# LoRA products over two sequences each: B gathered in another form, and the next tile's LoRA chain placed one chunk later

## The chip, the cores and the metric

The kernel runs on one NeuronCore of one Trainium2 chip. The metric is the device time of one execution in microseconds. A core has TensorE (PE in the profile), whose weight loads have a row of their own (PEld), VectorE (DVE), ScalarE (ACT), GpSimd (POOL) and SyncE (SP, which issues transfers). Each engine works through its own list of instructions in order. Engines wait for each other through semaphores.

## The reference, cut to what matters

```python
x = x + cond(x, ...)              # first block: a small net per session, masked by channel and length
gate = x @ W_gate.T + (x @ A_gate[i].T) @ B_gate[i].T * 0.5
up   = x @ W_up.T   + (x @ A_up[i].T)   @ B_up[i].T   * 0.5
act  = silu(gate) * up
down = act @ W_down.T + (act @ A_down[i].T) @ B_down[i].T * 0.5
x = x + down
```

x is 128 sequences of 32 rows and 512 columns, in float32. The inner width is 1376. Each sequence has an adapter index `i`, one of 16, and each adapter has rank 16. So the LoRA terms (those with A and B) differ from sequence to sequence, and the dense terms do not.

## The kernel before

**Numbers as halves.** Float32 accuracy is kept by writing each operand as a sum of two float16 numbers, high and low (`hi` and `lo`). A dense product is three float16 products: high by high, high by low, low by high. The scale of a tile depends on its largest element, so the maximum of x over all partitions has to be known before x is split, and the maximum of `act` before `act` is split. GpSimd finds these with an all-reduce over partitions (`all_x_max`, `all_act_max`).

**Tiles and chunks.** The rows are worked through in 16 tiles, numbered 0 to 15, of 256 rows, which is 8 sequences in two halves `s` of 128 rows (4 sequences). The inner width is cut into 11 chunks, 0 to 10, of 128. For one chunk `gate_up` (L1299) makes 24 products of 256 columns into one of two PSUM banks `gu_ps` (L1315: the x products, 4 blocks of 512 by 3 pairs of halves by gate and up), and then 8 LoRA products of 128 columns (L1327). ScalarE takes tanh of the gate (L764), VectorE makes `silu` (L1064) and `act` (L1067) and the chunk's maximum (L1054). Chunk c+2 may start on TensorE when `act` of chunk c is there, since there are two banks.

**The LoRA chain.** `lora_t` on TensorE (L1286, L1287) multiplies x by the gathered A of the 4 sequences of each half. VectorE masks the result (`t_parts`, L1037), so that each row keeps only the 16 ranks of its own sequence, and adds the parts for A high and A low (`tm`, L1044). TensorE transposes `tm` (`transpose_t`, L1296). ScalarE copies out the high half (`t_hi`, L754), VectorE the low half (`t_lo`, L1050). The stationary operand of a LoRA product is the gathered B: 128 partitions are 2 halves of B by 4 sequences by 16 ranks. A product covers 128 rows (4 sequences), and there are two for each, by the high and by the low half of `tT`.

**Order of the work.** Each engine's order is written out by hand in its block, in a function `step(t, ...)` for each tile. Here `n` is the next tile, and the first two chunks of a tile (`EARLY`) run at the end of the step of the tile ahead of it. A step on TensorE is: chunks 2 to 10 of t; after chunk 3 the first block's `hidden(n)`, after chunk 4 its `first_out(n)`, after chunk 9 `lora_t(n)`, after chunk 10 `transpose_t(n)`; chunks 0 and 1 of n; then `down(t)` (L1331). VectorE has in between `first_out(n, s)` (three operations over 512 columns each, L991 to L997) after chunks 4 and 5, `x_scale`, `x_lo`, `x_unscale` after chunk 6, and `lora_t(n)` after chunk 9. GpSimd gathers by indirect transfer (`gather`, L519): the rows of B from a table in HBM (`b_up_tab`, written once at the start), the session weights, and B_down; and it copies the A of each sequence (L556, L572). Ahead of each all-reduce that others wait for stands a spare one (`ready_all_reduce`, L578).

**The first tile.** While tile 0 runs, the weights are still being made ready: TensorE transposes them (L1243), ScalarE and VectorE split them (`hi_parts`, L689, and `lo_parts`, L983), a few groups behind each chunk (`prep_with`). The bank `x_ps` is lent to the first block of tile 1 for a while (`X_LENT`), so that transposes then have two banks in place of three.

## Time and profile before

| | |
|---|---|
| runs, median (lowest to highest) | 999.39 us (998.72 to 1001.07), 3 runs |
| profiled execution, its own time | 1000.37 us |
| its span | 998.6 us |
| mean granted TensorE clock | 0.989 |
| PE busy | 944.5 us, 95% of the span |
| PEld, DVE, ACT, POOL busy | 712.6, 545.0, 288.4, 246.1 us |
| L1315, x products | 4224, chain share 42% |
| L1337, products with W_down | 1056, chain share 23% |
| L1327, LoRA products | 1408, chain share 7% |

The span runs from the first to the last instruction. A busy PE is counted by modelled ends of pipelined matmuls, so the length of one matmul there is longer than its share of a stream. The chain is the work that ended last, followed back through what each piece waited for; in it a matmul counts with its share of the stream.

### The profile page before, as it was taken

The page shows a single profiled execution, that of the slowest core. Times are in us where ns is not written, and L with a number is a line of the kernel's source. Part 1 is how long each engine was busy: PE and PEld are TensorE (multiplying, and loading weights), DVE is VectorE, ACT ScalarE, POOL GpSimd, SP SyncE. Part 2 cuts the span into 40 slices and gives each one's busy share as a digit, 9 for nine tenths or more (in the row PEclk, how much of TensorE's full clock was granted, in tenths as well). Part 3 has the DMA queues.
Part 4 walks back from the last instruction along what each step waited for, and adds up shares of the span by engine and source line. Part 5 has one row for each costly group of instructions (what it writes and reads, how often), then busy time and mean ns, then how long its engine had stood idle before and what let it go on. Part 6 is the DMA issues. An engine that isn't in the chain of part 4 may idle for free.

```text
span 998.6 us, 21735 instructions
## 1 busy us (share of the span) xinstructions
PE 944.5 (95%) x8600; PEld 712.6 (71%) x8600; DVE 545.0 (55%) x1227; ACT 288.4 (29%) x513; POOL 246.1 (25%) x480
## 2 busy tenths in 40 slices
PE   2787789999999999999999999999999999999998
PEld 2555675868777696868777686868687786868684
DVE  5876674645546273646546372746465463736343
ACT  3754452323223131323222231213232231312211
POOL 1220025132231414032321414040323214140110
PEclk9999899999999999999999999999999999999999
DMA  9850323121031313021111313031211213131000
GB/s 215 320 169 1 135 80 119 29 78 48 18 108 25 112 23 114 22 83 54 56 60 26 111 25 113 22 114 23 82 54 34 83 25 112 25 111 23 28 7 22
DMA packets 61984, 72.58 MB, mean 73 GB/s; under 512 B 39729, under 2 KB 43002, under 8 KB 61882
## 3 DMA queue, kind: packets, MB, share of 16 engines
q1 hardware_dynamic: 54186, 42.86, 14.7%
q0 software_dynamic: 7168, 28.32, 8.6%
q8 instruction: 68, 1.11, 0.5%
q14 instruction: 34, 0.28, 0.1%
q10 hardware_dynamic: 528, 0.00, 0.0%
HBM read 50.98 MB, written 11.80 MB: 63 GB/s over the span
## 4 chain that ended last, share of the span: by engine, by line
PE 85%; DVE 6%; ACT 3%; issue 3%; DMA 3%; SPq 1%; POOL 0%; ACTq 0%; DVEq 0%; POOLq 0%
PE gu_ps L1315 42%; PE d_ps L1337 23%; PE gu_ps L1327 7%; PE o_ps L1371 2%; DMA xT<-x_split_late 2%; PE h_ps L1270 2%; PE h_ps L1260 2%; PE d_ps L1342 1%; PE h_ps L1286 1%; DVE sq_own L931 1%; PE o_ps L1372 1%; PE d_ps L1243 1%; DMA b_gu<-b_up_tab,idx 1%; PE h_ps L1296 1%; PE h_ps L1287 1%
## 5 line engine op out<-in xcount | busy, mean ns | idle before, releaser
L1315 PE MATMUL gu_ps<-xT,w_gu 128*128 128x256 f16 x4224 | 495.1, 274 | 0.5 <-DVE w_gu L983 0.5
L1315 PEld LDWEIGHTS gu_ps<-xT,w_gu 128*128 128x128 f16 x4224 | 408.4, 98 | 77.0 <-issue 22.3
L1337 PE MATMUL d_ps<-dn,act_t 128*128 128x512 f16 x1056 | 240.1, 381 | 2.0 <-DVE dn L983 2.0
L764 ACT ACTIVATE th<-gu_ps,u_gu 128x256 f32<-128x256 f32 x176 | 81.1, 469 | 433.8 <-PE gu_ps L1327 433.7
L1337 PEld LDWEIGHTS d_ps<-dn,act_t 128*128 128x128 f16 x1056 | 101.9, 98 | 117.6 <-ACT dn L689 2.2
L1064 DVE SCALAR_TENSOR_TENSOR silu<-th,gu_ps 128x256 f32<-128x256 f32 x176 | 73.4, 417 | 187.0 <-ACT th L764 185.0
L1327 PE MATMUL gu_ps<-tT,b_gu 128*128 128x128 f16 x1408 | 107.4, 219 | 2.1 <-DMA b_gu<-b_up_tab,idx 2.1
L1327 PEld LDWEIGHTS gu_ps<-tT,b_gu 128*128 128x128 f16 x1408 | 93.3, 98 | 6.3 <-issue 2.3
L1067 DVE SCALAR_TENSOR_TENSOR act<-gu_ps,u_gu,silu 128x256 f32<-128x256 f32 x176 | 85.2, 484 | 6.2
L1105 DVE SCALAR_TENSOR_TENSOR o_tile<-d_ps,a_exp,x 128x512 f32<-128x512 f32 x32 | 24.0, 750 | 102.3 <-PE d_ps L1342 102.3
L1054 DVE TENSOR_REDUCE a_max<-act 128x1 f32<-128x256 f32 x176 | 73.1, 415 | 3.3
L1084 DVE SCALAR_TENSOR_TENSOR act_t<-act,a_exp,act_t 128x512 f16<-128x512 f32 x96 | 60.7, 701 | 12.9 <-ACT act_t L772 12.9
L772 ACT ACTIVATE act_t<-act,a_exp 128x512 f16<-128x512 f32 x96 | 57.2, 674 | 35.6 <-DVE a_exp L1078 35.6
L589 POOL PARTITION_ALL_REDUCE a_max<-a_max x16 | 5.6, 351 | 239.7 <-DVE a_max L1073 239.7
L572 POOL COPY ad_g<-dn 128x352 f16 x128 | 58.7, 481 | 24.3 <-DVE bd_out L983 12.8
L519 POOL DMA_INDIRECT bd_g<-b_dn_tab,idx x32 | 31.4, 981 | 98.3 <-PE d_ps L1342 86.3
L556 POOL COPY ag_g<-a_gu 128x256 f16 x128 | 45.7, 401 | 4.9 <-issue 4.8
L777 ACT ACTIVATE tdT<-o_ps 128x256 f16<-128x256 f32 x16 | 6.1, 384 | 128.3 <-PE o_ps L1380 128.3
L519 POOL DMA_INDIRECT w_sess_g<-in_L_cond_W_sess,idx x32 | 37.1, 1158 | 18.5 <-POOL idx L515 13.7
L537 POOL TENSOR_TENSOR w_masked<-w_sess_g,cols 128x64 f32<-128x64 f32 x30 | 9.6, 333 | 109.0 <-issue 109.0
L519 POOL DMA_INDIRECT b_gu<-b_up_tab,idx x32 | 34.0, 1063 | 8.1 <-issue 8.1
L1089 DVE TENSOR_TENSOR td_parts<-o_ps,lora_mask_dn 128x256 f32<-128x256 f32 x16 | 6.8, 425 | 48.4 <-PE o_ps L1372 48.4
(196 smaller groups left out, 921.5 us busy)
## 6 DMA issues: line engine op xcount, KB each, us to landing
x<-in_x SPq DMA_DIRECT2D x32, 256.0 KB, 4.3
out<-o_tile SPq DMA_DIRECT2D x32, 256.0 KB, 2.6
b_up_tab<-bg_out SPq DMA_DIRECT2D x8, 352.0 KB, 3.0
wgu_st<-in_L_cond_W_down SPq DMA_DIRECT2D x2, 1376.0 KB, 7.1
wgu_st<-in_L_cond_W_gate SPq DMA_DIRECT2D x1, 2560.0 KB, 11.9
wgu_st<-in_L_cond_W_up SPq DMA_DIRECT2D x1, 2560.0 KB, 11.3
dn<-in_L_cond_A_down SPq DMA_DIRECT2D x1, 1376.0 KB, 6.4
w_gu<-in_L_cond_B_gate SPq DMA_DIRECT2D x2, 640.0 KB
```

Source lines behind the costliest of these rows:

```text
L519: nc.gpsimd.indirect_dma_start(dst, None, table, bass.IndirectOffsetOnAxis(ap=idx[t.par][:, s, column:column + 1].bitcast(U32), axis=0)).t ...
L556: nc.gpsimd.tensor_copy(ag_g[b // BPS][:, :, b % BPS, :], table[:, :, bass.ds(a * RANK, RANK)]).then_inc(ag_ready, 1)
L572: nc.gpsimd.tensor_copy(ad_g[b // BPS][:, :, b % BPS, :], table[:, :, bass.ds(a * RANK, RANK)]).then_inc(ad_ready, 1)
L764: nc.scalar.activation(th[:, (t.par + c) % 2, :], gu_ps[(t.par + c) % 2][:, 0, :], ACT.Tanh, scale=u_gu[t.par][:, 0:1].bitcast(F32)).then_ ...
L772: nc.scalar.activation(act_t[:, 0, c, :], act[:, c, :], ACT.Copy, scale=a_exp[:, 2:3].bitcast(F32)).then_inc(acthi_ready, 1)
L1054: nc.vector.tensor_reduce(a_max[:, c:c + 1], act[:, c, :], AX_X, ALU.max, apply_absolute_value=True).then_inc(amax_part, 1)
L1064: nc.vector.scalar_tensor_tensor(silu[:, k, :], th[:, k, :], 1.0, gu_ps[k][:, 0, :], ALU.add, ALU.mult).then_inc(silu_ready, 1)
L1067: nc.vector.scalar_tensor_tensor(act[:, c, :], gu_ps[k][:, 1, :], u_gu[t.par][:, 1:2].bitcast(F32), silu[:, k, :], ALU.mult, ALU.mult).the ...
L1084: nc.vector.scalar_tensor_tensor(act_t[:, 1, c, :], act[:, c, :], a_exp[:, 2:3].bitcast(F32), act_t[:, 0, c, :], ALU.mult, ALU.subtract).t ...
L1315: nc.tensor.matmul(bank[:, g, :], w_gu[:, h, i, columns(g)], xT[t.par][:, j, h, :], start=g + h + k == 0, stop=False)
L1327: mm = nc.tensor.matmul(bank[:, g, s * P:(s + 1) * P], b_gu[t.par][s][:, columns(g)], tT[t.par][:, j, g, s * P:(s + 1) * P], start=False, ...
L1337: nc.tensor.matmul(d_ps[s][:, :], act_t[:, i, c, s * P:(s + 1) * P], w_dn[:, c, j, :], start=first and k == 0, stop=False)
```

## The change

B is gathered by pairs of sequences. A gathered tile has 4 copies of 2 sequences by 16 ranks on its 128 partitions: high and low of B, each for the high and for the low half of `tT`. `tT` holds its high half on those partitions where the new column `t_is_low` is 0 and its low half where it is -1. So one product takes the place of two, over 64 rows (2 sequences) and not 128: there are still 8 LoRA products for each chunk, of 64 columns. For each tile 8 gathers replace 2, since there are 2 halves by 2 pairs by 2 pieces of the width: piece 0 has chunks 0 to 4, piece 1 chunks 5 to 10. The buffers are no longer doubled by tile parity: piece 0 of the next tile is gathered when chunk 4 of this tile is done, piece 1 at the start of the tile's own step. On GpSimd `all_x_max(n)` stands directly behind the gathers of piece 0, ahead of the copies of A_down, and each all-reduce has its own spare one. On VectorE the masked parts are added up first (`t_sum`). `lora_t(n)` moves behind chunk 10, `transpose_t(n)` behind the x products of the next tile's chunk 0, and that chunk's LoRA products behind the x products of chunk 1. In the first tile the second `first_out` moves from chunk 5 to between the groups of chunk 4, the lent bank comes back after chunk 3's groups, and the scales of A_down and B_down are made one chunk earlier.

```diff
+B_CHUNKS = [5, FC - 5]
+B_WIDTH = [n * P for n in B_CHUNKS]
+PPS = BPS // 2
...
-        X_LENT = (at[FIRST_WITH], at[FIRST_WITH + 3])
+        X_LENT = (at[FIRST_WITH], at[FIRST_WITH + 1])
+        TAIL_AFTER = at[FIRST_WITH + 1] + 2
...
-        SCALE_DN_AB_WITH, SCALE_DN_W_WITH = 4, 8
+        SCALE_DN_AB_WITH, SCALE_DN_W_WITH = 3, 8
...
+            for q in range(PPS):
+                nc.gpsimd.iota(pair_sel_i[:, q, :].rearrange("b (d k n) -> b d k n", d=4, n=RANK), [[0, 4], [1, 2], [0, RANK]],
+                               base=2 * q, channel_multiplier=-1).then_inc(s_iota, 1)
...
-            def gather_b_gu(t):
+            def gather_b_gu(t, k):
                 pool.wait_ge(idx_ready, t.n + 1)
 
-                if not isinstance(t.n, int) or t.n > 0:
-                    pool.wait_ge(gu_psum, FC * (t.n - 1))
+                if t.n > 0:
+                    pool.wait_ge(gu_psum, FC * (t.n - 1) + (B_CHUNKS[0] if k == 0 else FC))
                 for s in range(SPT):
-                    gather(b_gu[t.par][s][:, :], b_up_tab, t, s, 1, bg_loaded[t.par])
+                    for q in range(PPS):
+                        gather(b_gu[k][s][q][:, :, :].rearrange("p g n -> p (g n)"), b_up_tab[k], t, s, 2 + q, bg_loaded[k])
...
+                    gather_b_gu(t, 1)
                     if has_next:
                         masked_weights(t.next())
-                        gather_b_gu(t.next())
                         gather_a_gu(t.next())
                     gather_bd(t)
+                    readied = READIED_FIRST + 2 * t.n - 1
+                    if has_next:
+                        ready_all_reduce(readied)
+                        gather_b_gu(t.next(), 0)
+                        all_x_max(t.next())
                     gather_ad(t)
-                    ready_all_reduce(READIED_FIRST + t.n)
-                    if has_next:
-                        all_x_max(t.next())
+                    ready_all_reduce(readied + (1 if has_next else 0))
                     all_act_max(t)
...
-                nc.scalar.activation(tT[t.par][:, 0, :, :].rearrange("p g (s n) -> p s g n", s=SPT), tT_ps,
+                nc.scalar.activation(t_high[:, :, :, :], tT_ps,
...
+                        if c == FIRST_WITH + 1:
+                            hi_parts(prep_with[c][0], TAIL_AFTER)
+                            first_out(n, 1)
+                            hi_parts(TAIL_AFTER, prep_with[c][1])
+                        else:
+                            hi_parts(*prep_with[c])
...
+                if has_next:
+                    t_hi(n)
...
+                nc.vector.tensor_tensor(t_sum[:, :, :, :], t_parts[:, :, 0, :, :], t_parts[:, :, 1, :, :], ALU.add
+                                        ).then_inc(tsum_ready, 1)
+                dve.wait_ge(tsum_ready, t.n + 1)
                 for s in range(SPT):
-                    nc.vector.tensor_tensor(tm[:, s, :, :, :], bc(t_parts[:, s, 0, :, :], 2, 2), bc(t_parts[:, s, 1, :, :], 2, 2),
+                    pairs = [t_sum[:, s, :, q * 2 * RANK:(q + 1) * 2 * RANK] for q in range(PPS)]
+                    nc.vector.tensor_tensor(tm[:, s, :, :, :], bc(pairs[0], 2, 4), bc(pairs[1], 2, 4),
                                             ALU.add).then_inc(tm_ready, 1)
             def t_lo(t):
                 dve.wait_ge(thi_ready, t.n + 1)
-                at = [tT[t.par][:, k, :, :].rearrange("p g (s n) -> p s g n", s=SPT) for k in range(2)]
-                nc.vector.tensor_tensor(at[1], tT_ps, at[0], ALU.subtract).then_inc(tlo_ready, 1)
+                nc.vector.scalar_tensor_tensor(tT[t.par][:, :, :, :], t_high[:, :, :, :], t_is_low[:, 0:1], tT_ps, ALU.mult, ALU.add
+                                               ).then_inc(tlo_ready, 1)
...
                 act_max_own(t)
                 if has_next:
+                    lora_t(n)
+                act_scale(t)
+                if has_next:
                     t_lo(n)
-                act_scale(t)
                 if is_first(t):
...
+                gate_up_x(t, c)
+                if before_lora is not None:
+                    before_lora()
+                gate_up_lora(t, c)
+
+            def gate_up_x(t, c):
...
+            def gate_up_lora(t, c):
+                bank = gu_ps[(t.par + c) % 2]
                 if c == 0:
-                    pe.wait_ge(thi_ready, t.n + 1)
                     pe.wait_ge(tlo_ready, t.n + 1)
-                    pe.wait_ge(bg_loaded[t.par], 16 * SPT * (t.pair + 1))
+                    pe.wait_ge(bg_loaded[0], 16 * SPT * PPS * (t.n + 1))
+                if c == B_CHUNKS[0]:
+                    pe.wait_ge(bg_loaded[1], 16 * SPT * PPS * (t.n + 1))
+                k = int(c >= B_CHUNKS[0])
+                at = (c - k * B_CHUNKS[0]) * P
 
                 for g in range(2):
                     for s in range(SPT):
-                        for j in range(2):
-                            mm = nc.tensor.matmul(bank[:, g, s * P:(s + 1) * P], b_gu[t.par][s][:, columns(g)],
-                                                  tT[t.par][:, j, g, s * P:(s + 1) * P], start=False, stop=g + s + j == 3)
+                        for q in range(PPS):
+                            tok = slice(q * 2 * ROWS, (q + 1) * 2 * ROWS)
+                            mm = nc.tensor.matmul(bank[:, g, s * P:(s + 1) * P][:, tok], b_gu[k][s][q][:, g, at:at + P],
+                                                  tT[t.par][:, s, g, tok], start=False, stop=g + s + q == 3)
                 mm.then_inc(gu_psum, 1)
...
-                             9: [lambda: lora_t(n)],
-                             10: [lambda: transpose_t(n)]}
+                             10: [lambda: lora_t(n)]}
                 for c in range(EARLY, FC):
                     gate_up(t, c)
                     for do in extra.get(c, ()):
@@ -1421,7 +1481,11 @@
                         prep_transposes(*prep_with[c])
                 if has_next:
                     for c in range(EARLY):
-                        gate_up(n, c)
+                        gate_up_x(n, c)
+                        if c == 0:
+                            transpose_t(n)
+                    for c in range(EARLY):
+                        gate_up_lora(n, c)
                         if is_first(t):
                             prep_transposes(*prep_with[FC + c])
                 down(t, has_next)
```

The first place is TensorE at the end of a step, from chunk 10 of tile 6 to the product with W_down. `gu_ps<-xT` rows are x products, `gu_ps<-tT` rows LoRA products, `h_ps<-ident,tm` the transposes. Before:

```order
L1287 MATMUL h_ps<-ag_g,xT 128x128
L1315 MATMUL gu_ps<-xT,w_gu 128x256 x24
L1327 MATMUL gu_ps<-tT,b_gu 128x128 x8
L1296 MATMUL h_ps<-ident,tm 128x128 x4
L1315 MATMUL gu_ps<-xT,w_gu 128x256 x24
L1327 MATMUL gu_ps<-tT,b_gu 128x128 x8
L1315 MATMUL gu_ps<-xT,w_gu 128x256 x24
L1327 MATMUL gu_ps<-tT,b_gu 128x128 x8
L1337 MATMUL d_ps<-dn,act_t 128x512 x22
```

And of the change, from the last of the 16 products of `lora_t`, which now follow chunk 10:

```order
L1337 MATMUL h_ps<-ag_g,xT 128x128
L1371 MATMUL gu_ps<-xT,w_gu 128x256 x24
L1346 MATMUL h_ps<-ident,tm 128x128 x4
L1371 MATMUL gu_ps<-xT,w_gu 128x256 x24
L1388 MATMUL gu_ps<-tT,b_gu 128x64 x16
L1398 MATMUL d_ps<-dn,act_t 128x512 x22
```

Behind `lora_t` TensorE now has one chunk's x products ahead of the transposes, where it had all of chunk 10, and the LoRA products of chunks 0 and 1 stand together.

The second place is VectorE at the same point, from the end of chunk 10 to the first split of `act`. Before:

```order
L1054 TENSOR_REDUCE a_max<-act 128x1
L1073 TENSOR_REDUCE a_max<-a_max 128x1
L1050 TENSOR_TENSOR tT<-h_ps,tT 128x2x2x128
L1007 TENSOR_SCALAR a_exp<-a_max 128x1
L1009 TENSOR_SCALAR a_exp<-a_exp 128x1
L1012 TENSOR_SCALAR a_exp<-a_exp 128x1
L1078 TENSOR_SCALAR a_exp<-a_exp,ku 128x1
L1084 SCALAR_TENSOR_TENSOR act_t<-act,a_exp,act_t 128x512 x5
```

And of the change:

```order
L1093 TENSOR_REDUCE a_max<-act 128x1
L1112 TENSOR_REDUCE a_max<-a_max 128x1
L1072 TENSOR_TENSOR t_parts<-h_ps,lora_mask_gu 128x512
L1078 TENSOR_TENSOR t_sum<-t_parts 128x256
L1083 TENSOR_TENSOR tm<-t_sum 128x256 x2
L1042 TENSOR_SCALAR a_exp<-a_max 128x1
L1044 TENSOR_SCALAR a_exp<-a_exp 128x1
L1047 TENSOR_SCALAR a_exp<-a_exp 128x1
L1117 TENSOR_SCALAR a_exp<-a_exp,ku 128x1
L1088 SCALAR_TENSOR_TENSOR tT<-t_high,t_is_low,h_ps 128x512
L1123 SCALAR_TENSOR_TENSOR act_t<-act,a_exp,act_t 128x512 x5
```

The masking and adding, which stood behind chunk 9, now stand behind chunk 10's maximum, with one operation more, and the low half of `tT` comes behind the scale of `act`.

## Rows read from the trace of the kernel before

**Rows 1.** Stretches: length, busy us (instructions) of PE, PEld, DVE, ACT, POOL; PEclk, DMA share, GB/s.

```profile
447.60:502.75 55.15, 55.15 (x522) 41.81 (x521) 29.51 (x67) 14.42 (x27) 14.87 (x29) 1.00 0.20 62
462.85:471.44 8.59, 8.59 (x91) 7.74 (x89) 7.43 (x19) 2.71 (x5) 0.35 (x1) 1.00 0.13 29
102.10:107.20 5.10, 5.10 (x26) 3.61 (x24) 1.08 (x2) 0.69 (x1) 0.00 (x0) 0.51 0.01 3
```

**Rows 2.** Chain that ended last, in tile 6: start us, length us, what.

```profile
447.76 2.62 PE gu_ps L1315 x24
450.38 0.45 PE gu_ps L1327 x8
```

**Rows 3.** The same chain, in the product with A_down.

```profile
490.54 0.06 PE o_ps L1371
490.60 0.03 PE o_ps L1372
```

**Rows 4.** Timeline of TensorE's weight loads there: start us, length us, engine, line, what.

```profile
490.44 0.10 PEld L1371 LDWEIGHTS o_ps<-ad_g,act_t 128*128 128x128 f16 x1
490.46 0.10 PEld L1372 LDWEIGHTS o_ps<-ad_g,act_t 128*128 128x128 f16 x1
```

**Rows 5.** Timeline of TensorE, tile 6, same columns; [idle before <-releaser].

```profile
457.50 0.61 PE L1327 MATMUL gu_ps<-tT,b_gu 128*128 128x128 f16 x8
...
475.90 2.78 PE L1315 MATMUL gu_ps<-xT,w_gu 128*128 128x256 f16 x24
...
478.97 0.61 PE L1296 MATMUL h_ps<-ident,tm 128*128 128x128 f32 x4
```

**Rows 6.** Timeline of TensorE's weight loads at chunk 9 of tile 6.

```profile
471.50 0.11 PEld L1315 LDWEIGHTS gu_ps<-xT,w_gu 128*128 128x128 f16 x2 [0.17 <-DVE act L1067]
```

**Rows 7.** Timeline of VectorE, chunks 5 to 7 of tile 6.

```profile
462.85 0.42 DVE L1064 SCALAR_TENSOR_TENSOR silu<-th,gu_ps 128x256 f32<-128x256 f32 x1 [0.37 <-ACT th L764]
...
470.96 0.48 DVE L1067 SCALAR_TENSOR_TENSOR act<-gu_ps,u_gu,silu 128x256 f32<-128x256 f32 x1
```

**Rows 8.** Timeline of VectorE, chunks 9 and 10 of tile 6.

```profile
476.14 0.68 DVE L1037 TENSOR_TENSOR t_parts<-h_ps,lora_mask_gu 128x512 f32<-128x512 f32 x1
...
476.86 0.76 DVE L1044 TENSOR_TENSOR tm<-t_parts 128x256 f32<-128x256 f32 x2
...
481.11 0.17 DVE L1073 TENSOR_REDUCE a_max<-a_max 128x1 f32<-128x11 f32 x1
...
481.19 0.68 DVE L1050 TENSOR_TENSOR tT<-h_ps,tT 128x512 f16<-128x512 f32 x1
```

**Rows 9.** Timeline of ScalarE at chunk 10 of tile 6.

```profile
479.17 0.47 ACT L764 ACTIVATE th<-gu_ps,u_gu 128x256 f32<-128x256 f32 x1 [3.91 <-PE gu_ps L1327]
479.61 0.60 ACT L754 ACTIVATE tT<-h_ps 128x512 f16<-128x512 f32 x1
```

**Rows 10.** Timeline of GpSimd, tile 6.

```profile
448.56 0.98 POOL L519 DMA_INDIRECT bd_g<-b_dn_tab,idx  x1 [5.36 <-PE d_ps L1342]
...
461.19 0.48 POOL L578 PARTITION_ALL_REDUCE idle_max<-idle_max  x1 [5.80 <-issue]
...
466.30 0.35 POOL L583 PARTITION_ALL_REDUCE x_max<-x_max  x1 [4.63 <-DVE x_max L1002]
...
494.76 0.94 POOL L519 DMA_INDIRECT b_gu<-b_up_tab,idx  x1 [0.30 <-issue]
```

**Rows 11.** Waits of TensorE: who waited for whom, total us, times, longest us.

```profile
PE h_ps L1286 <- DMA xT<-x_split_late: 1.6, 4, 0.7
```

**Rows 12.** Timeline of TensorE, the first tile.

```profile
101.27 1.09 PE L1243 MATMUL d_ps<-ident,wgu_st 128*128 128x128 f32 x4 [4.30 <-DVE w_gu L983]
...
112.42 0.63 PE L1243 MATMUL d_ps<-ident,dn 128*128 128x128 f32 x4 [3.73 <-DVE w_gu L983]
```

**Rows 13.** Timeline of the start: TensorE and GpSimd.

```profile
8.24 0.25 POOL L506 IOTA sel_i<- 4x128 int32 x1
...
12.14 0.47 PE L1211 MATMUL o_ps<-ids4f,sel 4*128 4x32 f32 x2
```

More of the change, by code:

```diff
@@ L198, in cond_resid_kernel @@
         prep.close()
+        b_gu = [None, [[sb(f"b_gu_1{s}{q}", [P, 2, B_WIDTH[1]], F16) for q in range(PPS)] for s in range(SPT)]]
         act_t = sb("act_t", [P, 2, FC, TOK], F16)
-        b_gu = [None, [sb(f"b_gu_1{s}", [P, 2 * FP], F16) for s in range(SPT)]]
         o_tile = [sb(f"o_tile_{s}", [P, H], F32) for s in range(SPT)]
@@ L213, in cond_resid_kernel @@
         g_more_late = sb("g_more_late", [P, 2, H], F32)
-        sb("rest_of_w_down", [P, 2304], F32)
-        tm = sb("tm", [P, SPT, 2, 2, BPS * RANK], F32)
+        sb("rest_of_w_down", [P, 2048], F32)
+        tm = sb("tm", [P, SPT, 2, BPS, PPS * RANK], F32)
+        t_sum = sb("t_sum", [P, SPT, 2, BPS * RANK], F32)
         th = sb("th", [P, 2, TOK], F32)
@@ L220, in cond_resid_kernel @@
         act = sb("act", [P, FC, TOK], F32)
-        b_gu[0] = [sb(f"b_gu_0{s}", [P, 2 * FP], F16) for s in range(SPT)]
+        b_gu[0] = [[sb(f"b_gu_0{s}{q}", [P, 2, B_WIDTH[0]], F16) for q in range(PPS)] for s in range(SPT)]
         xT = [sb(f"xT_{p}", [P, 2, HC, TOK], F16) for p in range(2)]
@@ L232, in cond_resid_kernel @@
         t_parts = sb("t_parts", [P, SPT, 2, 2, BPS * RANK], F32)
-        tT = [sb(f"tT_{p}", [P, 2, 2, TOK], F16) for p in range(2)]
+        t_high = sb("t_high", [P, SPT, 2, P], F16)
+        tT = [sb(f"tT_{p}", [P, SPT, 2, P], F16) for p in range(2)]
         junk = [xT[1][:, :, :, :].rearrange("p t c n -> p (t c n)").bitcast(BF16),
@@ L273, in cond_resid_kernel @@
         ws_loaded = [sem(f"w_sess_gathered_{p}") for p in range(2)]
-        bg_loaded = [sem(f"b_gu_gathered_{p}") for p in range(2)]
+        bg_loaded = [sem(f"b_gu_gathered_{k}") for k in range(2)]
         bd_loaded = sem("b_dn_gathered")
@@ L457, in _ @@
                     sp.wait_ge(s_plo, done)
-                    for t in range(2):
-                        sp.dma_start(b_up_tab[t * AR + h * P:t * AR + (h + 1) * P, g * FP:(g + 1) * FP],
-                                     bg_out[:, h, t, g * FP:(g + 1) * FP]).then_inc(s_up_out, 16)
+                    for k in range(2):
+                        store_b_up(k, g, h)
             for s in range(SPT):
@@ L619, in _ @@
             pool.wait_ge(s_up_out, 16 * 4 * SPT)
-            gather_b_gu(first)
+            gather_b_gu(first, 0)
             def first_step(t):
@@ L671, in step @@
                     pool.wait_ge(bd_loaded, 16 * SPT * (t.n + 1))
-                    pool.wait_ge(bg_loaded[t.par], 16 * SPT * (t.pair + 1))
+                    for k in range(2):
+                        pool.wait_ge(bg_loaded[k], 16 * SPT * PPS * (t.n + 1))
                     pool.wait_ge(x1_ready, SPT * (t.n + 1))
@@ L1158, in step @@
                              FIRST_WITH + 2: [lambda: first_out(n, 1), lambda: x_max_own(n)],
-                             6: [lambda: x_scale(n), lambda: x_lo(n, 0), lambda: x_lo(n, 1), lambda: x_unscale(n)],
-                             9: [lambda: lora_t(n)]}
+                             6: [lambda: x_scale(n), lambda: x_lo(n, 0), lambda: x_lo(n, 1), lambda: x_unscale(n)]}
+                    if is_first(t):
+                        del extra[FIRST_WITH + 2]
                 for c in range(EARLY, FC):
```

71 lines of the change are left out of this document (45 added, 26 removed).

## The prediction, made before the changed kernel was run

> **What bounds the kernel now.** I read the clock first, then the chain that ended last, then one steady tile on the timeline, engine by engine. In tile 6, from one chunk 2 to the next, TensorE has work in all of the 55.15 us, at the full granted clock of 1.00, while VectorE is busy 29.51, GpSimd 14.87 and ScalarE 14.42 us [rows 1]. So a steady tile costs what TensorE's stream costs, and the reader is to see what a chunk is made of: 2.62 us of x products and 0.45 us for 8 LoRA products [rows 2], which is 0.056 us for one of 128 columns. Tiles 1 to 14 have this form. Two places are less slack than the 29.51 us suggest. From `silu` of chunk 5 at 462.85 to the end of `act` of chunk 7 at 470.96 + 0.48 = 471.44 [rows 7], VectorE is busy 7.43 of 8.59 us [rows 1], the rest being a wait for ScalarE's split of x and hand-overs. And chunk 9, which needs `act` of chunk 7, waited 0.17 us for it and starts at 471.50 [rows 6]. VectorE's chain is therefore already even with TensorE there. In the first tile the picture is another one: stands of 4.30 and 3.73 us for VectorE's `lo_parts` (`w_gu`, L983) [rows 12], and between them a chunk 5 that takes 5.1 us at a granted clock of 0.51, the lower of the two levels [rows 1].
>
> **The LoRA products.** The number stays 8 for each chunk, each with a load of 128 weight columns, and the columns halve from 128 to 64. The trace has this form: in the product with A_down, products of 128 and of 64 columns alternate, and the chain gives 0.06 and 0.03 us [rows 3]; half of 0.056 is 0.028, and I take 0.029. The question is whether the load can keep up. The loads there start at 490.44 and 490.46 [rows 4], the shortest distance between two loads of 128 columns that the trace has, but every second one has 0.06. So the bounds are 0.029 (each product paced by its columns), 0.043 (the mean of such a pair, if only the mean of the loads is sustained) and 0.056 (no gain). I take 0.029, since in the pairs each product already goes at the pace of its own columns. A chunk then saves 8 x (0.056 - 0.029) = 0.21 us.
>
> The Trainium skill (TensorE: Matmul & The Clock Gate, Back-to-back issue gap) says that in a stream of loads and products both set the distance, and gives about 81 ns for products of 128 columns; if loads set the pace, halving the columns would save nothing. By that page this term would be 0 and the whole sum 997, as in the first rival below. The trace has 0.056 us where the page has 0.081, so the measurement decides against the figure, and leaves the rule itself open for eight products of 64 columns in a row.
>
> **Which chunks count.** The first block's work hangs on the end of chunk 4, which is at 457.50 + 0.45 = 457.95 [rows 5]. Chunks 2 to 4 are bound by TensorE: 3 x 0.21. Chunk 5 ends 0.21 earlier, and `silu` of chunk 5 follows tanh, so VectorE's chain of 8.59 us starts 0.21 earlier, and it has not a single operation less. Chunk 9 starts behind it. Chunks 6, 7 and 8 therefore save nothing: TensorE stands at chunk 9 for about 0.17 + 3 x 0.21 = 0.80 us in place of 0.17. Behind it chunks 9, 10 and the next tile's 0 and 1 count again. That is 8 chunks, 8 x 0.21 = 1.69 us before rounding.
>
> **The moved chain.** Before, `lora_t` ran from the end of chunk 9 at 471.50 + 2.62 + 0.45 = 474.57 to 475.90, so 1.33 us [rows 5, 6], and VectorE's part hid under chunk 10. Now count from the end of chunk 10 (478.97 in the trace, where the transposes start [rows 5]). TensorE needs 1.33 + 2.62 = 3.95 us for `lora_t` and chunk 0 over x. VectorE finishes chunk 10's own maximum at 481.11 + 0.17, that is 2.31 later; the next operation starts at 2.22 [rows 8]. Then come `t_parts`, 0.72 to the next start, the new `t_sum` at about 0.46 (a float32 operation of 256 columns, estimated from the pair of `tm`, 0.76 for two, and a hand-over), and the two `tm`, 0.76 [rows 8]: 4.16. So the transposes wait about 0.26, and 0.31 with the first load exposed. This is where the stall goes, and next in line is `tT`: `t_hi` starts 0.64 behind the transposes and takes 0.60 [rows 5, 9], the new `t_lo` about 0.68 as the old one [rows 8], so `tT` is there at about 6.2, and TensorE gets to the LoRA products at 7.3. They do not wait; without chunk 1's x products ahead of them they would, by 1.5. On ScalarE `t_hi` now waits for the transposes and `act_hi` is queued behind it, starting at about 5.4, while `down` starts at 7.8; its first pair is ready at about 6.1. On VectorE `act_lo` starts at 6.2 and has until 12 or later. Both are free.
>
> A steady tile saves 1.69 - 0.31 = 1.38 us; 14 of them 19.3 us. Tile 15 has no next tile and no first block, so its chunks 2 to 10 save 9 x 0.21 = 1.9 us.
>
> **Transfers and GpSimd.** In 4 tiles `lora_t` waited for transposed x, 1.6 us in all, 0.7 at most [rows 11]. It now comes a chunk later, so these go: 1.6 us. Eight gathers in place of two, at a distance of about 1.3 us (0.94 and 0.30 to the next [rows 10]), add 8 us to GpSimd's 14.87 of 55.15, and double the bytes. Piece 0 of the next tile stands ahead of `all_x_max`. The spare all-reduce takes 5.80 us of set-up [rows 10]; it now follows the gathers of B_down, which begin at 448.56, 0.8 after the chunk 2 that follows `down` (2.6 for two) [rows 2, 10], and so ends about 0.8 + 2.6 + 5.8 + 0.5 = 9.7 us behind that start. Chunk 4 ends at about the same time (457.95 is 10.3 behind the start, less 0.6). Four gathers take 5.2 us, so GpSimd is free at about 5.6 behind chunk 4, and x's maximum was asked of it at 466.30, 8.3 behind chunk 4 [rows 5, 10]. A reserve of 2.7 us hides them; without it each microsecond late stops VectorE in `x_scale`, and then chunk 9. Set-up comes only in the change from the masking of the session weights to an all-reduce, and the order of the change has one such place in a tile, as before. Piece 1 is asked for about 25 us ahead of chunk 5. Both are counted at nothing.
>
> **The first tile.** The start gets two iotas (0.20 from start to start, 0.25 long [rows 13]), two small products (a pair of such passes 0.47 long [rows 13], 0.29 to the next) and some short VectorE operations, all on the way to the tables: an estimate of 1.5 us later. Then the stand of 3.73 us [rows 12] goes, as the second `first_out` no longer stands ahead of those `lo_parts` and there are three banks; that of 4.30 loses about 1.9, since the third group then waits for ScalarE's copy alone; chunk 5 runs less long at the lower clock, about half of the 5.1 - 3.1 = 2.0 [rows 1]; three chunks save 0.6. Against that, VectorE's chain of `tm` stands behind three `lo_parts`, and two batches of transposes come together behind chunk 1, an estimate of 2 us. The sum is -3.7 - 1.9 - 1.0 - 0.6 + 1.5 + 2 = -3.7; with the shift of later waits I take -5, with bounds of 0 and -8.
>
> **The sum.** 19.3 + 1.9 + 1.6 + 5 = 27.8 us off the profiled execution's 1000.37: 972.6. The median of the runs is 1.0 lower, 999.39, so 971.6, say 972. With the bounds of the first tile and 0.1 us either way for each tile's stands, the likeliest case reaches from 966 to 978.
>
> **The rivals.** 1. The loads hold the pace. At 0.043 a chunk saves 0.10, a tile 0.83 - 0.31 = 0.52, and in all 7.3 + 0.9 + 1.6 + 5 = 14.8: 985. At 0.056 a tile loses the 0.31 of the transposes, 4.3 in all, and keeps 6.6 elsewhere: 997. For it speaks that no eight such products stand in a row in the trace; against it that the pairs go at the pace of their columns [rows 3, 4]. 2. VectorE's chain is not the limit (its maxima overlap more than I think, or the operations are shorter without TensorE at its heels). Then all 11 chunks count and the 0.17 goes: 2.32 + 0.17 - 0.31 = 2.18 a tile, 30.5 + 1.9 + 1.6 + 5 = 39.0: 960. Against it: the 7.43 of 8.59 us busy [rows 1]. 3. Slower: the clock. TensorE gets two new stands in each tile, 0.80 at chunk 9 and 0.31 at the transposes. If the granted clock falls there as in the first tile, where a chunk took 5.1 for 3.1 us [rows 1], one such chunk for each tile costs 2.0 x 14 = 28 and takes back all, and two give 1028. It decides from a stand somewhere between 0.17, behind which tile 6 kept 1.00 [rows 1, 6], and 4.30, behind which chunk 5 had 0.51 [rows 1, 12]. I hold 0.80 to be too short, but it is unproven; 1010 stands for the case.
>
> **How the numbers follow.** The likeliest case has 0.60, the loads at 0.043 or so 0.12 (978 to 990) and at 0.056 0.08 (990 to 1000), VectorE not the limit 0.09, the clock 0.07, and 0.04 go to something late on GpSimd or in the first tile that eats the gain. The range from 960 to 986 holds the first case, most of the second and most of the fourth, 0.8. Within 0.2% is 997.4 to 1001.4, about what a measurement of this kernel can tell from no change: a third of the 0.056 case and some of the last ones, 0.05. Slower is 0.07 for the clock and 0.01 of the rest. Faster is 0.87.
>
> **What the profile would show.** Right: LoRA products (L1388) with 0.23 to 0.24 us for 8 in the chain; a period of 53.8 us for a steady tile; a wait of weight loads for `act` of about 0.8 us at chunk 9; a wait of the transposes for `tm` of about 0.3; no wait for transposed x; PEclk 1.00 in steady tiles; `x_max` on GpSimd waiting for VectorE and not the reverse. Wrong: 0.3 us or more for 8 LoRA products, no stand at chunk 9, a PEclk under 1.00 behind one, or a wait for `b_gu`.

## The result, and the profile after

| | before | after |
|---|---|---|
| runs, median (lowest to highest) | 999.49 us (998.72 to 1001.07), 4 runs | 973.62 us (972.30 to 973.98), 4 runs |
| profiled execution, its own time | 1000.37 us | 973.49 us |
| its span | 998.6 us | 971.7 us |
| mean granted TensorE clock | 0.989 | 0.993 |

The ratio of the times is 0.9737, with a 95% interval from 0.972 to 0.9754. The change gains 25.9 us where the prediction had 27.8. Four parts make up the 26.9 us of the span, but for rounding. The first tile, up to chunk 2 of tile 1, ends 7.2 us earlier (170.07 before, 162.84 after). Tiles 1 to 14, from there to chunk 2 of tile 15, are 16.6 shorter (774.9 and 758.3). Chunks 2 to 10 of tile 15 are 1.9 shorter (27.6 and 25.7). The last store ends 3.3 us behind the start of VectorE's last operation, where it was 4.4; no step of the prediction has this part, and why it is shorter is not shown (it is 3.7 in run 3 below, a kernel without the change).

First the stretches of the profile after, with the columns of [rows 1]: tile 6 from chunk 2 to chunk 2, VectorE's chain from `silu` of chunk 5 to `act` of chunk 7, and chunk 5 of the first tile.

```profile
433.93:488.06 54.13, 53.01 (x523) 39.58 (x521) 30.19 (x68) 14.32 (x27) 21.92 (x36) 1.00 0.31 90
448.16:457.10 8.94, 8.02 (x92) 7.14 (x89) 7.78 (x19) 3.19 (x6) 5.35 (x10) 1.00 0.47 133
101.10:103.90 2.80, 2.80 (x33) 2.53 (x31) 2.70 (x5) 0.69 (x1) 0.00 (x0) 1.00 0.02 6
```

A steady tile takes 54.13 us where it took 55.15, so it saves 1.02 and not 1.38. TensorE now has 53.01 us of work in it: 1.1 us are stands, which before were none. VectorE's chain, which was to stay at 8.59 us, takes 8.94. The clock stays at 1.00.

The chain that ended last, in tile 6:

```profile
436.55 0.23 PE gu_ps L1388 x8
...
470.40 0.47 PE gu_ps L1388 x16
```

Eight LoRA products take 0.23 us in place of the 0.45 of [rows 2], and the 16 of chunks 0 and 1 take twice that: 0.029 us for one.

The timeline of TensorE's weight loads at chunk 9 and at the transposes of tile 6; the first row answers to [rows 6]:

```profile
457.16 0.88 PEld L1371 LDWEIGHTS gu_ps<-xT,w_gu 128*128 128x128 f16 x9 [1.11 <-DVE act L1106]
...
467.12 0.42 PEld L1346 LDWEIGHTS h_ps<-ident,tm 128*128 128x128 f32 x4 [0.41 <-DVE tm L1083]
```

The loads of chunk 9 wait 1.11 us for `act` of chunk 7 (forecast 0.80), and those of the transposes 0.41 for `tm`. The products of chunk 9 themselves stand 0.99 us. Now VectorE, chunks 5 to 7 and the end of chunk 10, which answers to [rows 7, 8]:

```profile
453.87 1.75 DVE L1066 SCALAR_TENSOR_TENSOR x_split_late<-x,x_exp,x_split_late 128x512 f16<-128x512 f32 x2 [0.85 <-ACT x_split_late L772]
...
456.62 0.48 DVE L1106 SCALAR_TENSOR_TENSOR act<-gu_ps,u_gu,silu 128x256 f32<-128x256 f32 x1
...
465.10 0.68 DVE L1072 TENSOR_TENSOR t_parts<-h_ps,lora_mask_gu 128x512 f32<-128x512 f32 x1
465.82 0.45 DVE L1078 TENSOR_TENSOR t_sum<-t_parts 128x256 f32<-128x256 f32 x1
466.30 0.76 DVE L1083 TENSOR_TENSOR tm<-t_sum 128x256 f32<-128x256 f32 x2
```

`t_sum` and `tm` take what was estimated. But the pair of `x_lo` (L1066) takes 1.75 us. In the same place of the kernel before it took 1.41:

```profile
468.55 1.41 DVE L1031 SCALAR_TENSOR_TENSOR x_split_late<-x,x_exp,x_split_late 128x512 f16<-128x512 f32 x2 [0.85 <-ACT x_split_late L749]
```

What runs beside it after the change is on GpSimd:

```profile
443.28 0.38 POOL L596 PARTITION_ALL_REDUCE idle_max<-idle_max  x1 [6.10 <-issue]
...
448.62 0.95 POOL L536 DMA_INDIRECT b_gu<-b_up_tab,idx  x1 [0.30 <-issue]
451.62 0.36 POOL L601 PARTITION_ALL_REDUCE x_max<-x_max  x1 [2.06 <-DVE x_max L1037]
452.37 0.48 POOL L590 COPY ad_g<-dn 128x352 f16 x1 [0.40 <-issue]
...
454.40 2.54 POOL L590 COPY ad_g<-dn 128x352 f16 x4 [0.20 <-issue]
457.55 0.48 POOL L590 COPY ad_g<-dn 128x352 f16 x1 [0.60 <-issue]
```

The gathers of piece 0 are done in time, and x's maximum waits for VectorE with 2.06 us to spare (forecast 2.7). Behind it now come the copies of A_down's parts, from 452.37 to 458.0, over the whole pair of `x_lo`. In the kernel before they followed the gathers of B_down and were over at 455.4, 7 us ahead of the chain's start at 462.85:

```profile
450.79 2.26 POOL L572 COPY ad_g<-dn 128x352 f16 x5
...
454.91 0.48 POOL L572 COPY ad_g<-dn 128x352 f16 x1 [0.51 <-issue]
```

Over the whole kernel (line, engine, operation, count; busy us, mean ns of one; idle before), first before and then after:

```profile
L1031 DVE SCALAR_TENSOR_TENSOR x_split_late<-x,x_exp,x_split_late 128x512 f16<-128x512 f32 x28 | 19.8, 748 | 11.9 <-ACT x_split_late L749 11.9
L1066 DVE SCALAR_TENSOR_TENSOR x_split_late<-x,x_exp,x_split_late 128x512 f16<-128x512 f32 x28 | 24.5, 913 | 11.9 <-ACT x_split_late L772 11.9
```

So one `x_lo` went from 748 to 913 ns.

The first tile, TensorE. The first row is chunk 4; the next two show the wait that answers to the 4.30 of [rows 12] and the chunk 5 that follows; the last two are the transposes of `tm` and chunk 1 of the next tile:

```profile
90.88 5.27 PE L1371 MATMUL gu_ps<-xT,w_gu 128*128 128x256 f16 x24
...
100.63 0.63 PE L1293 MATMUL x_ps<-ident,wgu_st 128*128 128x128 f32 x4 [2.21 <-ACT ob_buf L766]
101.10 2.78 PE L1371 MATMUL gu_ps<-xT,w_gu 128*128 128x256 f16 x24
...
133.43 1.08 PE L1346 MATMUL h_ps<-ident,tm 128*128 128x128 f32 x4 [2.08 <-DVE tm L1083]
134.31 4.06 PE L1371 MATMUL gu_ps<-xT,w_gu 128*128 128x256 f16 x24
```

The stand is 2.21 us and ends with ScalarE's copy, that of 3.73 is gone, and chunk 5 runs at full clock. But the lower clock is not gone from this tile: chunk 4 takes 5.27 us at a granted clock of 0.50, where it took 4.45 before, and chunk 1 of the next tile takes 4.06 at 0.67.

### The profile page after: what moved, and what is told of

The parts are those of the page before. It is cut to its first block, busy times and chain, and to the rows that moved or that the text cites. A ratio compares the mean times of both kernels' runs of the same rounds, so it can differ in the third digit from the quotient of the medians.

```text
span 971.7 us, 21999 instructions
## 1 busy us (share of the span) xinstructions
PE 907.9 (93%) x8604; PEld 675.7 (70%) x8604; DVE 554.7 (57%) x1246; ACT 286.7 (30%) x513; POOL 353.4 (36%) x592
## 3 DMA queue, kind: packets, MB, share of 16 engines
q8 instruction: 68, 1.11, 0.5%
## 4 chain that ended last, share of the span: by engine, by line
PE 70%; DVE 18%; ACT 5%; issue 5%; DMA 1%; POOL 0%; POOLq 0%; ACTq 0%; DVEq 0%
PE gu_ps L1371 32%; PE d_ps L1398 24%; PE gu_ps L1388 3%; DVE silu L1103 2%; DVE act L1106 2%; PE o_ps L1432 2%; PE h_ps L1320 2%; ACT th L787 2%; DVE a_max L1093 2%; PE h_ps L1310 2%; DVE x_split_late L1066 1%; PE d_ps L1403 1%; DVE ob_buf L1026 1%; DVE tm L1083 1%; DVE x L1030 1%
## 5 line engine op out<-in xcount | busy, mean ns | idle before, releaser
L1371 PE MATMUL gu_ps<-xT,w_gu 128*128 128x256 f16 x4224 | 494.2, 274 | 14.3 <-DVE act L1106 14.2
L536 POOL DMA_INDIRECT b_gu<-b_up_tab,idx x128 | 132.4, 1034 | 49.0 <-issue 46.0
L590 POOL COPY ad_g<-dn 128x352 f16 x128 | 68.9, 548 | 37.3 <-issue 23.4
L1388 PE MATMUL gu_ps<-tT,b_gu 128*128 128x64 f16 x1408 | 67.5, 193 | 1.7 <-DMA b_gu<-b_up_tab,idx 1.7
L1388 PEld LDWEIGHTS gu_ps<-tT,b_gu 128*128 128x128 f16 x1408 | 63.2, 98 | 5.7 <-DVE tT L1088 1.9
L536 POOL DMA_INDIRECT bd_g<-b_dn_tab,idx x32 | 34.1, 1065 | 73.1 <-PE d_ps L1403 57.2
L596 POOL PARTITION_ALL_REDUCE idle_max<-idle_max x33 | 12.3, 374 | 90.6 <-issue 90.6
L536 POOL DMA_INDIRECT w_sess_g<-in_L_cond_W_sess,idx x32 | 32.9, 1028 | 18.5 <-POOL idx L532 12.5
```

Source lines behind the costliest of these rows:

```text
L536: nc.gpsimd.indirect_dma_start(dst, None, table, bass.IndirectOffsetOnAxis(ap=idx[t.par][:, s, column:column + 1].bitcast(U32), axis=0)).t ...
L590: nc.gpsimd.tensor_copy(ad_g[b // BPS][:, :, b % BPS, :], table[:, :, bass.ds(a * RANK, RANK)]).then_inc(ad_ready, 1)
L1371: nc.tensor.matmul(bank[:, g, :], w_gu[:, h, i, columns(g)], xT[t.par][:, j, h, :], start=g + h + k == 0, stop=False)
L1388: mm = nc.tensor.matmul(bank[:, g, s * P:(s + 1) * P][:, tok], b_gu[k][s][q][:, g, at:at + P], tT[t.par][:, s, g, tok], start=False, stop= ...
```

## The experiments

Eleven kernels, each timed beside the kernel before. Unless said otherwise each is the changed kernel with one edit.

| run | us, median (lowest to highest) | ratio to before, 95% interval | steady tile, us |
|---|---|---|---|
| changed kernel | 973.62 (972.30 to 973.98) | 0.972 to 0.9754 | 54.13 |
| 1. copies wait for `x_lo` | 968.68 (967.33 to 968.95) | 0.9672 to 0.970 | 53.79 |
| 2. second `x_lo` behind chunk 7 | 957.18 (956.62 to 957.87) | 0.9559 to 0.9586 | 52.97 |
| 3. the spread in the kernel before | 999.44 (997.55 to 1002.37) | 0.9986 to 1.0014 | 54.97 |
| 4. old places of the chain | 971.52 (968.81 to 974.96) | 0.9702 to 0.9748 | 53.81 |
| 5. old places and the spread | 972.71 (971.96 to 975.90) | 0.9706 to 0.9759 | 53.73 |
| 6. transposes three products later | 969.59 (967.58 to 972.86) | 0.9683 to 0.9725 | 53.80 |
| 7. products of 32 columns | 994.52 (992.49 to 995.03) | 0.9935 to 0.9972 | 55.42 |
| 8. A_down's copies first | 985.62 (985.42 to 987.07) | 0.9837 to 0.9872 | 54.78 |
| 9. first tile's old order | 981.07 (979.66 to 984.83) | 0.9797 to 0.9829 | 54.12 |
| 10. longer stands | 1004.78 (1002.24 to 1006.47) | 1.0035 to 1.0069 | 56.42 |
| 11. edits 1, 2 and 6 together | 952.25 (950.87 to 952.70) | 0.9508 to 0.954 | 52.64 |

**1. Do GpSimd's copies slow `x_lo`?**

```diff
                         all_x_max(t.next())
+                        pool.wait_ge(xlo_ready, SPT * (t.n + 2))
                     gather_ad(t)
```

> GpSimd copies the A of A_down (ad_g) only when VectorE has finished x_lo of the next tile; all else as in the changed kernel. Theory: in the changed kernel these copies run beside x_lo and make one x_lo 0.91 us in place of 0.75, which is 0.34 us for the pair on the chain from silu of chunk 5 to act of chunk 7. Then x_lo goes back to 0.75, the stand at chunk 9 from 0.99 to 0.65, and the time by 14 x 0.34 = 4.7 us, to 969. Rival: x_lo is longer for another reason (transfers of the gathers, the place of its operands): x_lo stays at 0.91 and the time at 973.6.

Measured 968.68, 4.9 us less. The same row of this kernel:

```profile
L1067 DVE SCALAR_TENSOR_TENSOR x_split_late<-x,x_exp,x_split_late 128x512 f16<-128x512 f32 x28 | 19.8, 749 | 11.9 <-ACT x_split_late L773 11.9
```

`x_lo` is back at 749 ns, and the waits of chunk 9 for `act` fall from 14.2 to 9.5 us in all. So the copies are the cause. The Trainium skill (SBUF — State Buffer, Who interferes with whom) says that a VectorE operation with two inputs from SBUF contends with a GpSimd instruction that reads SBUF. Here `x_lo` is such an operation and the copies are such instructions, and the trace agrees: 0.91 us beside them, 0.75 without; `silu` and `act`, which take one input from PSUM, stay at 417 and 484 ns before and after. Gathers beside `act_lo`, also of two SBUF inputs, leave it at 746 ns before and 747 after.

**2 and 3. Is VectorE's chain the limit, and was it one before?**

```diff
-                             6: [lambda: x_scale(n), lambda: x_lo(n, 0), lambda: x_lo(n, 1), lambda: x_unscale(n)]}
+                             6: [lambda: x_scale(n), lambda: x_lo(n, 0)],
+                             7: [lambda: x_lo(n, 1), lambda: x_unscale(n)]}
```

> The second x_lo and x_unscale stand behind chunk 7 on VectorE and no longer behind chunk 6; all else as in the changed kernel. Theory (VectorE's chain from silu of chunk 5 to act of chunk 7 holds chunk 9): the chain loses 0.87 + 0.3 = 1.2 us, the stand of 0.99 at chunk 9 goes, and 14 x 0.99 = 13.9 us with it, less up to 2 us in which lora_t again waits for transposed x: 960 to 962. Rival (the chain is not the limit, and the wait named there is only the last of several): the time stays within 2 us of 973.6.

Run 3 makes the same edit in the kernel before.

> The kernel before, with the second x_lo and x_unscale behind chunk 7; nothing of the change in it. Theory (before the change chunk 9 stood only 0.17 us for the chain, and lora_t behind chunk 9 needs transposed x): at most 2.4 us to gain, and lora_t waits about 1.3 us in each tile, 14 x 1.3 = 18 us: 1012 to 1018. Rival (the spread is worth as much here as in the changed kernel): 983.

In the changed kernel the edit gains 16.4 us, 14 x 1.16 = 16.2 by the steady tile: the stand of 0.99 goes, and the exposed first load with it (chunk 9's x products take 2.79 us in the chain behind the stand and 2.62 without). In the kernel before it changes nothing that can be measured. Both sides of the step are shown: the chain was just even with TensorE, and after the change it holds chunk 9. The expected 18 us of waits for transposed x in run 3 did not come: 1.9 us in all in its trace, since in most tiles transposed x is there 2.8 us behind the last `x_lo` (3.1 in run 5), not 4.5 to 5.3; I had taken the longest for the rule.

**4 and 5. What is the later place of the chain worth?** `lora_t` behind chunk 9 and the transposes behind chunk 10, on all three engines as before the change (the core of the edit on TensorE):

```diff
-                             10: [lambda: lora_t(n)]}
+                             9: [lambda: lora_t(n)],
+                             10: [lambda: transpose_t(n)]}
...
-                        gate_up_x(n, c)
-                        if c == 0:
-                            transpose_t(n)
-                    for c in range(EARLY):
-                        gate_up_lora(n, c)
+                        gate_up(n, c)
```

> lora_t stands behind chunk 9 again, the transposes behind chunk 10, chunk 0's LoRA products right behind its x products, VectorE's and ScalarE's parts where they were; the products over two sequences and the gathers stay as in the changed kernel. Theory (the prediction's: the moved chain costs the wait of the transposes and gives back the waits for transposed x): the wait of 0.41 us goes, 14 x 0.41 = 5.7 us, and waits for transposed x come back, 1.6 to 4 us: 969.5 to 972, a little faster than the changed kernel. Rival (the move is needed, as tT or the masked parts come late with shorter chunks): slower than the changed kernel, 976 or more, with waits of LoRA products for tT or of the transposes for tm.

Run 5 has the spread of run 2 as well.

> The second x_lo and x_unscale behind chunk 7 as in the run that spread them, and with it lora_t and the transposes back at their places of before. Theory (transposed x is there about 4.5 to 5.3 us after the last x_lo; chunk 9, which no longer stands, ends 2.2 us after it; the later place of lora_t is what gives the spread its room): lora_t waits 2.3 to 3 us for transposed x in each tile, 14 x 2.3 to 3 = 32 to 42 us more than the 957.2, less the 14 x 0.3 of the transposes: 985 to 995. Rival (the place of lora_t does not matter): the wait of the transposes goes and nothing comes, 953.

Run 4: 971.52, and its interval overlaps that of the changed kernel. So the times show no gain from the move by itself; in the profiled execution, the fastest of five, a steady tile is even 0.32 shorter without it, about the wait of the transposes. Run 5: 15.5 us over run 2, less than expected for the reason given under run 3, and by the expected mechanism (waits of TensorE, as in [rows 11]):

```profile
PE h_ps L1335 <- DMA xT<-x_split_late: 15.6, 14, 1.8
```

The later `lora_t` pays once `x_lo` is spread: it leaves the transposed x the time that the spread takes from it. Of the 15.5 us some 5 are in tile 1 alone (58.70 us, in run 2 53.65), where chunk 9 stood 2.93 us for `act`.

**6. The wait of the transposes.** They stand behind the first three x products of chunk 1:

```diff
-                        if c == 0:
-                            transpose_t(n)
+                        gate_up_x(n, c, (lambda: transpose_t(n)) if c == 1 else None)
...
+                        if g + h == 0 and after_three is not None:
+                            after_three()
```

> The transposes of tm stand behind the first three x products of the next tile's chunk 1 and no longer ahead of them; all else as in the changed kernel. Theory (the transposes wait for tm alone, and tT has 1 us of reserve): three products take 0.33 us, so the wait of 0.41 shrinks to about 0.08 and nothing waits for tT: 14 x 0.33 = 4.6 us less, 969. Rival (the reserve is not there): the wait goes over to the LoRA products of chunk 0, and the time stays at 973.6.

Measured 969.59, 4.0 us less, and the steady tile 0.33 shorter. The wait is gone in the steady tiles, and `tT` does not become late.

**7. Do the loads hold the pace of LoRA products?** Each product of 64 columns as two of 32 with the same B:

```diff
-                        for q in range(PPS):
-                            tok = slice(q * 2 * ROWS, (q + 1) * 2 * ROWS)
+                        for q, e in [(q, e) for q in range(PPS) for e in range(2)]:
+                            tok = slice((2 * q + e) * ROWS, (2 * q + e + 1) * ROWS)
```

> Each LoRA product of 64 columns is cut into two of 32 columns with the same B, so a chunk has 16 loads and 16 products for the same columns; all else as in the changed kernel. Theory (each product paced by its columns alone, no load in the way): 16 products take 0.23 to 0.24 us as 8 did, and the time stays at 973.6. Rival (a load of 128 weight columns needs its own 0.027 us or so, which products of 64 columns just cover): 16 take 0.43 to 0.47 us, each chunk that counts gets 0.2 to 0.23 us longer, 8 for each of 14 tiles, 9 in tile 15 and some in the first, in all 24 to 30 us: 998 to 1004.

The chain of this kernel:

```profile
442.36 0.39 PE gu_ps L1388 x16
```

That is 0.024 us for a product that has only half the columns of the 0.029, so it is not the columns alone that pace it. The rival is right in that something else takes over, but at 0.024 us, a little under the pace of 64 columns; whether that is the load, no run here separates. The time rose by 20.9 us, less than the 24 to 30 of the rival: 14 x 1.29 = 18.1 by the steady tiles and 1.5 in tile 15, with 1.3 left over. So the rule of the Trainium skill that the prediction weighed (TensorE: Matmul & The Clock Gate, Back-to-back issue gap), that loads and products both set the distance, changes nothing here at 64 columns; at 32 the trace agrees in that more than the columns sets it, and does not show that it is the loads.

**8. x's maximum without its new place on GpSimd.**

```diff
                     gather_bd(t)
+                    gather_ad(t)
                     readied = READIED_FIRST + 2 * t.n - 1
...
                         all_x_max(t.next())
-                    gather_ad(t)
```

> GpSimd copies the A of A_down ahead of the spare all-reduce, the gathers of piece 0 and x's maximum, as before; all else as in the changed kernel. Theory (the order on GpSimd is what keeps x's maximum in time, with a reserve of 2.06 us): the copies take 5.6 us, so x's maximum comes 3.5 us late, x_lo runs alone again (0.75 us each), and the stand at chunk 9 grows from 0.99 by 3.5 - 0.3 us: 14 x 3.2 = 45 us, 1018, and between 1005 and 1022 if the set-up of the all-reduce takes in part of the copies. Rival (GpSimd hides it, the copies of A_down fit into the wait for chunk 4): 969, as with copies that wait for x_lo.

Measured 985.62, 12.0 us over the changed kernel: the direction of the theory and a quarter of its size. GpSimd in a steady tile:

```profile
445.00 2.72 POOL L590 COPY ad_g<-dn 128x352 f16 x6
...
455.04 0.38 POOL L596 PARTITION_ALL_REDUCE idle_max<-idle_max  x1 [5.96 <-issue]
...
459.96 0.95 POOL L536 DMA_INDIRECT b_gu<-b_up_tab,idx  x1 [0.30 <-issue]
460.95 0.31 POOL L601 PARTITION_ALL_REDUCE x_max<-x_max  x1
```

The copies take 4.1 us, not 5.6, so the maximum comes about 1.5 us later than in the changed kernel, counted from chunk 2; `x_lo` runs at 1.41 for the pair again, and 0.65 remain for each of tiles 2 to 14, 8.4 us in all. The rest is tile 1, which takes 62.99 us where the changed kernel took 54.61: there chunk 9 stood 6.99 us for `act`, and its x products then took 5.30 us at a granted clock of 0.50. Against these 16.8 the first tile of this execution was 3.2 shorter, with fewer stretches at the lower clock, which leaves 13.6 in its span; it is the longest of its four.

**9. The first tile's order.** `X_LENT`, `SCALE_DN_AB_WITH` and the place of the second `first_out` as before:

```diff
-        X_LENT = (at[FIRST_WITH], at[FIRST_WITH + 1])
+        X_LENT = (at[FIRST_WITH], at[FIRST_WITH + 3])
...
-        SCALE_DN_AB_WITH, SCALE_DN_W_WITH = 3, 8
+        SCALE_DN_AB_WITH, SCALE_DN_W_WITH = 4, 8
```

> The first tile's order of before (the second first_out behind chunk 5, the lent bank back after chunk 5's groups, the scales of A_down and B_down one chunk later); all else as in the changed kernel, its later lora_t, its start and its gathers too. Theory (the prediction's: the stand of 3.73 us, 1.9 of the 4.30 and 1.0 of clock come from this order): 6.6 us and the shift of later waits come back, 980 to 982, with chunk 5 at a granted clock of about 0.5. Rival (the first tile gains by its shorter LoRA products and by the chain that moved behind chunk 10): within 2 us of 973.6. Steady tiles stay at 54.13 us by either.

Measured 981.07, 7.5 us more, the size that was forecast, but not all of it from where the forecast put it. The profiled execution, the longest of its runs at 984.83, has 11.3 us more in its span than the changed kernel: 6.2 in the first tile (on TensorE's timeline chunk 2 of tile 1 starts at 168.90, in the changed kernel at 162.68) and 5.1 in tile 1. In the first tile the stands of 4.30 and 3.69 us are back, with a chunk 5 of 4.09 and a chunk 6 of 4.45 us. Tile 1 was not forecast (timeline of TensorE, then two stretches with the columns of [rows 1]):

```profile
195.46 5.21 PE L1356 MATMUL gu_ps<-xT,w_gu 128*128 128x256 f16 x24 [4.12 <-DVE act L1099]
```

```profile
191.50:195.40 3.90, 0.00 (x0) 0.00 (x0) 3.10 (x7) 2.03 (x4) 3.90 (x8) 0.77 0.55 142
195.40:200.70 5.30, 5.24 (x31) 3.80 (x32) 1.65 (x4) 0.00 (x0) 0.03 (x1) 0.52 0.31 60
```

In tile 1 x's maximum came late (VectorE waited 3.11 us for it), chunk 9 stood for 4.12 us, and behind that stand it ran at a granted clock of 0.52, the lower level: 5.2 us for 2.8.

**10. How long a stand keeps the clock?** Both `first_out` behind chunk 5:

```diff
-                    extra = {FIRST_WITH + 1: [lambda: first_out(n, 0)],
-                             FIRST_WITH + 2: [lambda: first_out(n, 1), lambda: x_max_own(n)],
+                    extra = {FIRST_WITH + 1: [lambda: first_out(n, 0)] if is_first(t) else [],
+                             FIRST_WITH + 2: [lambda: first_out(n, 0), lambda: first_out(n, 1), lambda: x_max_own(n)],
```

> Both first_out stand behind chunk 5 on VectorE (in the first tile as before), so the chain from silu of chunk 5 to act of chunk 7 gets 2.1 us longer, and up to 1 us more as ScalarE refills ob_buf within it; all else as in the changed kernel. So TensorE stands about 3 to 4 us in each tile, where it stood 0.99. Theory (the granted clock keeps 1.00 behind a stand of this length): a steady tile gets 2.1 to 3.1 us longer, 14 times, 1003 to 1017. Rival (the clock falls behind it as in the first tile, where a chunk took 2 us more): 28 us more than that, 1031 to 1045, with PEclk under 1.00 behind chunk 9.

Measured 1004.78. A steady tile and TensorE's stands in it:

```profile
387.71:444.13 56.42, 53.18 (x523) 39.61 (x521) 30.28 (x68) 14.33 (x27) 21.44 (x36) 1.00 0.29 86
```

```profile
408.71 2.79 PE L1371 MATMUL gu_ps<-xT,w_gu 128*128 128x256 f16 x24 [1.61 <-DVE act L1106]
413.24 2.79 PE L1371 MATMUL gu_ps<-xT,w_gu 128*128 128x256 f16 x24 [1.50 <-DVE act L1106]
```

The delay came as two stands, of 1.61 and 1.50 us, and the clock stayed at 1.00. So its steady tiles tell of stands up to 1.6 us, not of the 3 to 4 that were meant.

**11. Together.**

> The three edits that each gained, together: the second x_lo and x_unscale behind chunk 7, the copies of A_down's parts behind x_lo, the transposes behind three x products of chunk 1. Theory (with x_lo spread the chain has reserve, so the later copies add nothing; the wait of the transposes for tm, still 0.3 to 0.4 us in each tile, goes): a steady tile of 52.6 us in place of 52.95, 14 x 0.33 = 4.6 us off the 957.2 of the spread x_lo: 952.6. Rival (edits overlap, the tile has another limit at 52.95): 957.

Measured 952.25. The steady tile of this kernel:

```profile
373.48:426.12 52.64, 52.64 (x522) 39.48 (x521) 29.74 (x68) 14.32 (x27) 21.05 (x36) 1.00 0.31 92
```

TensorE works in all of the 52.64 us. It is 47.8 us faster than the kernel before beside it (1000.06) and 21.4 faster than the changed kernel. That is what edits 2 and 6 give, 52.97 and 0.33 less; once `x_lo` is spread, the later copies add nothing to a tile, as expected.

## Why the prediction was right, and where it missed

The time (972 forecast, 973.6 measured) was right, with misses that cancel. In the span, tiles 1 to 14 gave 16.6 us where the sum had 20.9 (19.3, and the 1.6 of transposed x), the first tile 7.2 where it had 5, tile 15 the 1.9 that was forecast, and the last store 1.1 that stood in no term. That the total came within 1 us is luck: a chain that was mis-timed took 4.3 away, and two parts that have nothing to do with it gave 3.3 back.

- **LoRA products, right.** 0.029 us each, 0.21 us saved in a chunk. The rival of loads that hold the pace at 0.043 or 0.056 is out: with as many loads again, products of 32 columns go at 0.024 (run 7).
- **Which chunks count, right.** Chunks 6, 7 and 8 save nothing, since chunk 9 waits for VectorE; run 2 takes 1.2 us out of the chain and gets 1.16 for each tile, and its 957 is where the rival without this limit was put (960).
- **VectorE's chain of 8.59 us, which was only to start earlier: the step that failed**, and the row that shows it is the pair of `x_lo`. The chain has the same operations, but it took 8.94 us, since that pair got 0.34 longer. I had seen that x's maximum was put ahead of the copies of A_down, but priced GpSimd by its lateness alone, counted it at nothing, and did not ask what the copies would now run beside. That is 14 x 0.34 = 4.8 us by the trace and 4.9 by run 1: with it the forecast for a steady tile, 1.38, comes to 1.04, and 1.02 was measured.
- **The moved chain, right.** The transposes wait 0.41 us on the loads, where 0.26 to 0.31 was forecast; `tT` is not late; taking the wait away gives 4.0 us (run 6). The waits for transposed x went, as forecast. What the prediction did not see is that the move is worth some 15 us as soon as `x_lo` is spread (runs 2 and 5).
- **GpSimd's lateness, right but for tile 1.** The reserve is 2.06 us in tile 6. In tile 1 x's maximum comes directly behind the last gather, chunk 9 waits 1.3 us, and the tile takes 54.6. Without the new order there is no reserve, and the time is 985.6 (run 8).
- **The first tile, mis-sized.** -5 forecast, -7.2 measured. Chunk 10 starts at 122.42, before at 131.80: 9.4 us earlier. 7.8 of it is the order (in run 9 chunk 10 starts at 130.24), where the terms had 3.7 + 1.9 + 1.0 = 6.6. The clock's part came another way than the term had it: chunk 5 is at full clock and chunk 4 longer, 10.8 us for the x products of chunks 4 to 6 where it was 12.5. Ten shorter chunks give 2.1, where I had counted three with 0.6; and 1.3 is `lora_t`, which only moves behind chunk 10. Against that the start costs 1.9 in place of 1.5 (VectorE's first maximum starts at 17.71 and before at 15.78). From chunk 10 to chunk 2 of tile 1, 2.2 us come back, as forecast (2). All this is of single executions, and where the clock falls in this tile changes from one to the next: in runs 1, 8 and 10, whose edits leave this tile's order on TensorE as it is, chunk 2 of tile 1 starts at 161.34, 159.50 and 161.49, where it starts at 162.68 here. So the 7.2 could as well have been 10: how near it comes to the 5 is partly luck.
- **The clock, right for the stands that came.** In the steady tiles 0.99 and 1.6 us leave it at 1.00. The mechanism of the rival is real: in tile 1 it fell behind 4.12 us (run 9) and 6.99 us (run 8). In between, the traces do not give the line that the prediction looked for. In the first tile the same stand of 3.15 us was followed by a chunk 4 of 5.27 us in the changed kernel, of 4.45 in the kernel before, and of 2.78, at full clock, in run 10; the same 2.21 us by a chunk 5 of 2.78 in the changed kernel and of 4.45 in run 10; 2.08 us by a chunk 1 of 4.06 in the changed kernel and of 2.78 in run 8. The trace of before already had a fall behind 3.15 us and none behind 3.73. So from 2.1 to 3.7 us either level can follow, and the length of the stand alone does not decide.
